# A 61-row tile split over two row ranges of the array, in a recommendation tower on one core

### What does this kernel compute?

```python
# x: 512 samples x 39 fields x 32
hidden = x
for i in range(3):
    z = einsum('bmd,bnd->bmnd', x, hidden).reshape(B, -1, D)   # 39*39, 39*100, 39*100 rows
    cur = relu(einsum('bcd,co->bod', z, Ws[i]) + bs[i][None, :, None])   # 200 outputs
    if i != 2:
        hidden, direct = cur[:, :100], cur[:, 100:]
    else:
        direct = cur
    finals.append(direct)
h = concatenate([concatenate(finals, axis=1).sum(-1), dense_ctx], axis=1)
h = maximum(h @ W_top1 + b_top1, 0)
h = maximum(h @ W_top2 + b_top2, 0)
y = h @ W_top3
```

### Which lines change?

The 61-row tile of an A or C phase now has 125 rows and 128 columns: rows 0 to 60 hold the first half of the pixels and rows 64 to 124 the second, each with its row of ones, and the weights of the tile stand in both row ranges. Its two loads (x and hidden) become four, two each. PE works on it with two high matmuls, one on rows 0 to 60 and one on rows 64 to 124, and then two low ones on the same rows; before, it went high, low, high, low on rows 0 to 60. The low matmuls now take in the row of ones too. The splits by ACT, POOL and DVE and the product by DVE are 125 x 128 in place of 61 x 256.

```diff
+E1 = 64
+XROWS = E1 + EX + 1
...
-        hx = sb("hidden_extra", [P, COLS])
+        hx = sb("hidden_extra", [P, P])
...
-            return P if q < G else EX + 1
+            return P if q < G else XROWS
...
+        def cols_of(kind, q):
+
+            return P if kind != "B" and q == G else COLS
...
-                sp.dma_start(xb[0:EX, s, J, :], bass.AP(x2_dram.tensor, last, [[row, J], [0, 2 * G], [1, COLS]])
-                             ).then_inc(xb_loaded[kind], 16)
+                for e in range(DB):
+                    src = bass.AP(x2_dram.tensor, last + e * P, [[row, J], [0, 2 * G], [1, P]])
+                    sp.dma_start(xb[E1 * e:E1 * e + EX, s, J, 0:P], src).then_inc(xb_loaded[kind], 16)
...
-                sp.dma_start(hx[0:EX, :], bass.AP(first.tensor, first.offset, [[0, J], [COLS, 2 * G], [1, COLS]])
-                             ).then_inc(hx_loaded, 16)
+                for e in range(DB):
+                    src = bass.AP(first.tensor, first.offset + e * P, [[0, J], [COLS, 2 * G], [1, P]])
+                    sp.dma_start(hx[E1 * e:E1 * e + EX, :], src).then_inc(hx_loaded, 16)
...
-                pool.tensor_tensor(zl[0:k, s, 0:n, :], full_of(*key)[0:k, 0:n, :], zh[0:k, s, 0:n, :].bitcast(f32),
+                pool.tensor_tensor(zl[0:k, s, 0:n, 0:w], full_of(*key)[0:k, 0:n, 0:w], zh[0:k, s, 0:n, 0:w].bitcast(f32),
...
-                act.activation(zh[0:k, s, 0:n, :], full_of(*key)[0:k, 0:n, :], ACT.Copy).then_inc(zh_done, 1)
+                act.activation(zh[0:k, s, 0:n, 0:w], full_of(*key)[0:k, 0:n, 0:w], ACT.Copy).then_inc(zh_done, 1)
...
-                    dve.tensor_tensor(zf[0:EX + 1, s, 0, :], xps[0:EX + 1, J, :], hx[0:EX + 1, :], ALU.mult
+                    dve.tensor_tensor(zf[0:XROWS, s, 0, 0:P], xps[0:XROWS, J, 0:P], hx[0:XROWS, :], ALU.mult
...
+                if kind != "B" and last_q:
+                    w = T0 + (LT if kind == "C" else 0) + J * G
+                    for e in range(DB):
+                        k0, k1 = E1 * e, E1 * e + EX + 1
+                        pe.matmul(acc[kind][:, e, 0:2 * UNITS], zh[k0:k1, s, 0, 0:P], weights[k0:k1, w, :],
+                                  start=False, stop=False)
+                    for e in range(DB):
+                        k0, k1 = E1 * e, E1 * e + EX + 1
+                        last = pe.matmul(acc[kind][:, e, UNITS:2 * UNITS], zl[k0:k1, s, 0, 0:P],
+                                         weights[k0:k1, w, 0:UNITS], start=False, stop=True)
+                    last.then_inc(pe_used, 1)
+                    return
...
-        tiles[p, J * G] = m * HALF + n
-    tiles[EX, J * G] = F * HALF
+        tiles[p, J * G] = tiles[E1 + p, J * G] = m * HALF + n
+    tiles[EX, J * G] = tiles[E1 + EX, J * G] = F * HALF
```

More of the change, by code:

```diff
@@ L235, in tiles_of @@
             if q == G:
-                return [(0, base + J * G, EX + 1, EX)]
+                raise ValueError("the extra tile has its own matmuls")
             return [(u, base + J * q + u, P, P) for u in range(J)]
+        def cols_of(kind, q):
+            return P if kind != "B" and q == G else COLS
         def before(o):
@@ L423, in low_part @@
                     pool.wait_ge(pe_used, n0 - SLOTS)
-                n, k = granule_tiles(kind, q), rows_of(kind, q)
-                pool.tensor_tensor(zl[0:k, s, 0:n, :], full_of(*key)[0:k, 0:n, :], zh[0:k, s, 0:n, :].bitcast(f32),
+                n, k, w = granule_tiles(kind, q), rows_of(kind, q), cols_of(kind, q)
+                pool.tensor_tensor(zl[0:k, s, 0:n, 0:w], full_of(*key)[0:k, 0:n, 0:w], zh[0:k, s, 0:n, 0:w].bitcast(f32),
                                    ALU.subtract).then_inc(low_pool, 1)
@@ L478, in spread_x @@
                 s = "AC".index(kind)
-                act.wait_ge(xb_loaded[kind], 16 * (J + 2) * (i + 1 if kind == "A" else i))
+                act.wait_ge(xb_loaded[kind], 16 * (J + 3) * (i + 1 if kind == "A" else i))
                 if kind == "C":
@@ L615, in product @@
                 if q == G:
-                    dve.wait_ge(hx_loaded, 16 * (2 * i + 1 - (i > 0) + (kind == "C" and exists("A", i))
+                    dve.wait_ge(hx_loaded, 32 * (2 * i + 1 - (i > 0) + (kind == "C" and exists("A", i))
                                                  if i < BLOCKS else 2 * BLOCKS))
-                    dve.tensor_tensor(zf[0:EX + 1, s, 0, :], xps[0:EX + 1, J, :], hx[0:EX + 1, :], ALU.mult
+                    dve.tensor_tensor(zf[0:XROWS, s, 0, 0:P], xps[0:XROWS, J, 0:P], hx[0:XROWS, :], ALU.mult
                                       ).then_inc(z_done, 1)
```

### What did one profiled run look like?

How to read it: one execution, slowest core, us unless ns; L and a number is a source line. 1 busy time by engine, 2 the same in 40 slices (tenths; PEclk the granted TensorE clock), 3 DMA queues, 4 the chain that set the end, 5 groups by cost and what they waited for, 6 DMA issues and landing times.

```text
span 2787.3 us, 52170 instructions
## 1 busy us (share of the span) xinstructions
PE 2669.7 (96%) x17732; PEld 2608.8 (94%) x17732; DVE 1964.8 (70%) x2721; ACT 1522.3 (55%) x2261; POOL 2156.6 (77%) x1376
## 2 busy tenths in 40 slices
PE   0599999999999999999999999999999999999998
PEld 0499999999999999999999999999999999999996
DVE  3377777776777777777777677777777777767772
ACT  2355555555655555555555555555565555555552
POOL 6488888877888888877888888887787777777771
PEclk9899999999999999999999999999999999999999
DMA  4454444445544444445544444444554444444430
GB/s 126 115 134 123 122 118 122 127 109 133 133 112 125 124 115 125 120 120 125 132 127 113 124 126 111 127 124 114 129 133 119 118 119 127 112 121 125 110 107 23
DMA packets 420310, 332.34 MB, mean 119 GB/s; under 512 B 209462, under 2 KB 336630, under 8 KB 419939
## 3 DMA queue, kind: packets, MB, share of 16 engines
q1 hardware_dynamic: 415055, 326.44, 45.1%
q0 software_dynamic: 4992, 2.57, 0.6%
HBM read 306.96 MB, written 21.89 MB: 118 GB/s over the span
## 4 chain that ended last, share of the span: by engine, by line
PE 94%; DMA 2%; SPq 1%; issue 1%; POOL 1%; DVE 1%; ACT 0%; POOLq 0%; DVEq 0%; ACTq 0%
PE acc_C L730 29%; PE acc_A L730 28%; PE acc_C L732 13%; PE acc_A L732 13%; PE acc_B L730 7%; PE acc_B L732 3%; DMA x_shifted<-w_swapped 1%; POOL z_low L425 1%; SPq L281 1%; DVE weights L576 0%; DMA x_repeated<-w 0%; PE acc_B L757 0%; PE acc_C L752 0%; PE x_spread L752 0%; DMA x_three_times<-x_transposed_dram 0%
## 5 line engine op out<-in xcount | busy, mean ns | idle before, releaser
L425 POOL TENSOR_TENSOR z_low<-z_full,z_high 128x768 fp32r<-128x768 f32 (+3 forms) x1216 | 1999.4, 1670 | 560.4 <-ACT z_high L459 556.8
L459 ACT ACTIVATE z_high<-z_full 128x768 fp32r<-128x768 f32 (+3 forms) x1216 | 934.0, 777 | 727.0 <-PE acc_C L732 319.3
L730 PE MATMUL acc_C<-weights,z_high 128*128 128x400 f32 (+1 forms) x3968 | 1184.4, 365 | 4.8 <-DVE z_low L643 4.8
L730 PE MATMUL acc_A<-weights,z_high 128*128 128x400 f32 (+1 forms) x3968 | 1179.9, 364 | 6.5 <-ACT z_high L459 4.4
L732 PE MATMUL acc_A<-weights,z_low 128*128 128x200 f32 (+1 forms) x3968 | 1011.6, 255 | 0.0
L732 PE MATMUL acc_C<-weights,z_low 128*128 128x200 f32 (+1 forms) x3968 | 1010.9, 255 | 0.0
L630 DVE TENSOR_TENSOR z_full<-x_spread,hidden_repeated 128x768 f32<-128x768 f32 x896 | 824.1, 947 | 259.1 <-issue 202.7
L730 PEld LDWEIGHTS acc_C<-weights,z_high 128*128 128x128 f32 (+1 forms) x3968 | 744.5, 188 | 27.7 <-issue 27.6
L730 PEld LDWEIGHTS acc_A<-weights,z_high 128*128 128x128 f32 (+1 forms) x3968 | 745.2, 188 | 18.8 <-issue 12.6
L732 PEld LDWEIGHTS acc_A<-weights,z_low 128*128 128x128 f32 (+1 forms) x3968 | 758.3, 191 | 0.0
L732 PEld LDWEIGHTS acc_C<-weights,z_low 128*128 128x128 f32 (+1 forms) x3968 | 757.5, 191 | 0.0
(11 more groups left out here) (56 smaller groups left out, 548.6 us busy)
## 6 DMA issues: line engine op xcount, KB each, us to landing
hidden_repeated<-hidden_dram_B SPq DMA_DIRECT2D x320, 240.0 KB
hidden_repeated<-hidden_dram_A SPq DMA_DIRECT2D x320, 240.0 KB
x_shifted<-x_transposed_dram SPq DMA_DIRECT2D x192, 273.0 KB
x_repeated<-x_transposed_dram SPq DMA_DIRECT2D x384, 120.0 KB
hidden_dram_B<-hidden_transposed SPq DMA_DIRECT2D x256, 32.0 KB
hidden_dram_A<-hidden_transposed SPq DMA_DIRECT2D x256, 32.0 KB
x_repeated<-x_transposed_dram SPq DMA_DIRECT2D x128, 60.0 KB
x_three_times<-x_transposed_dram SPq DMA_DIRECT2D x192, 39.0 KB
```

The costliest lines, as they stand in the source:

```text
L425: pool.tensor_tensor(zl[0:k, s, 0:n, :], full_of(*key)[0:k, 0:n, :], zh[0:k, s, 0:n, :].bitcast(f32), ALU.subtract).then_inc(low_pool, 1)
L459: act.activation(zh[0:k, s, 0:n, :], full_of(*key)[0:k, 0:n, :], ACT.Copy).then_inc(zh_done, 1)
L730: pe.matmul(acc[kind][:, e, 0:2 * UNITS], high, weights[0:k_high, w, :], start=(q == 0 and u == 0), stop=False)
```

### What were the times without the change?

| what | before |
|---|---|
| median of 3 runs | 2790.28 us (2790.17 to 2791.04) |
| profiled execution | 2789.08 us |
| its span in the profile | 2787.3 us |
| PE busy | 2669.7 us, 96% |
| PEld busy | 2608.8 us, 94% |
| POOL busy | 2156.6 us, 77% |
| DVE busy | 1964.8 us, 70% |
| ACT busy | 1522.3 us, 55% |
| granted TensorE clock, mean | 0.995 of full speed |

### What was predicted before the run?

The prediction took PE to bound the kernel, its chain covering 94% of the span. A gain of 0.19 us in each of 128 61-row tiles, 24 us, took 2790 to 2766 us; the range was 2750 to 2787 us.

### Did it help?

Change in run time: -0.28%.

| what | before | after |
|---|---|---|
| median of 13 runs each | 2790.27 us | 2781.50 us (2777.51 to 2789.59) |
| ratio, 95% interval | | 0.9972 (0.9964 to 0.9981) |
| profiled execution | 2789.08 us | 2784.73 us |
| its span | 2787.3 us | 2782.7 us |
| PE busy | 2669.7 us, 96% | 2648.0 us, 95% |

The kernel became faster by 8.8 us, 0.3%. The forecast of 2766 us named the side and its range holds the time, but it asked for 24 us. Two things lie under the 8.8: a gain larger than forecast, and a loss that the forecast had put off the path.

A forecast was written before the change was run, and what follows sets the result against it.

The forecast's parts named there:

- PE sets the time: Whole kernel: the chain that ended last lies on PE for 94% of the span; POOL is next at 77%.
- a whole pair vanishes: 61-row tile, best case: one high and low matmul pair disappears, 0.29 us each time, 37 us in all.
- 0.19 us taken: 61-row tile, 128 times: the gain chosen for the forecast, 24 us in all, giving 2766 us.
- the lower bound: 61-row tile: four weight loads of about 0.11 us go one by one; gain 0.15 us, 19 us in all.
- The change keeps both switches between row heights: Both ends of the 61-row tile: wide gaps remain as the array changes row height; pairs there take 0.37 and 0.39 us.
- One more load in each of two places, and narrower splits: Loads and splits of the 61-row tile: should stay off the path, with POOL, busiest of the others, at 77%.
- Strongest way to slower: 61-row tile: row-group changes drain the array, about 0.09 us, three more times per tile, 35 us; chance of slower 0.11.

### Why was the prediction right on the side and wrong on the size?

The change made the kernel faster, from 2790.27 to 2781.50 us, 8.8 us where 24 were forecast. Two steps were off: the gain of the matrix engine (PE) was larger than forecast, about 36 us, and the loads, which the forecast put off the path, took back most of it. The main cause of the small gain is this loss of about 24 us: SP, which issues the loads one after another, got four more of them per block, about 3.0 us, and in the two blocks ahead of each new chunk of 128 samples it had no room for them. With the loads of the second half left out the changed kernel took 2757.19 us; with only these loads cut in halves, and PE as before, the old kernel took 2813.85 us, 23.6 us more than it did.

- *PE sets the time, so a faster tile shows in the time.* Right in the steady blocks: each went from 41.15 to 40.59 us.
- *The two halves of the pixels, on different rows and into different banks, run at once; the gain per tile lies between 0.15 us, if the weight loads go one by one, and 0.29 us, if a whole pair vanishes; 0.19 us taken.* The mechanism was right and its size too small. The loads to different rows go at once as the matmuls do, and the tile went from 0.76 to 0.47 us: 0.29 us, 128 times, 37 us. With both halves put back on the same rows, in the kernel without the second loads, the tile took 0.76 us again and the kernel 2789.39 us in place of 2757.19. The 0.11 us that the lower bound took for a load was the distance between two starts; the loads last 0.18 to 0.19 us. The Trainium skill says, in "TensorEngine Tiling (Array Packing)", Key Properties, that different tiles of the array can load weights and multiply in parallel; the 0.47 us agree.
- *The change keeps both switches between row heights.* Right: the gaps into and out of the tile are 0.19 and 0.18 us, as before, in place of 0.09 in steady work. The Trainium skill says, in "TensorEngine Tiling (Array Packing)", Key Properties, that a change of tiling mode drains the array; these gaps agree with it.
- *One more load in each of two places, and narrower splits, should stay off the path.* This step failed. The narrower splits did stay off it. The loads did not: the forecast looked at the busy shares of the compute engines, POOL's 77% as the highest, and never at the queue of SP, which has no such share. In a block that also stores x for the next chunk, a round of SP (its issues for one block) took 44.4 us before, 3.2 us longer than the 41.15 us block of PE that it feeds; over two such blocks SP's lead on PE just covered that. With 48.2 us against 40.59 it no longer does: `hidden_repeated` lands late, DVE waits up to 10.7 us for it, and PE starves. The loss at the three boundaries between chunks grew from 1.9 to 27 us.
- *Strongest way to slower: each change between row groups drains the array, 2825 us.* It did not happen; the two high matmuls start together and take 0.45 us for both.

About 16 us of the loss are waits of PE (27.5 us, against 11.3 before, without the three long ones for the first B phases). The mean granted clock fell from 0.995 to 0.991 of full speed, which over 2782.7 us is, as an estimate, another 11 us: after a wait of 3.5 us a pair of matmuls took 0.55 us in place of 0.29, until the clock came back some 6 us later.

Left open: the runs leave out or add the issue and the transfer of a load together. That the issue is what counts rests on the trace: in the filled blocks SP's issues follow almost without a gap, the DMA engines are no busier than before (a share of 0.48 and 0.50 over two such blocks, 0.51 and 0.53 before), and late loads landed 2.8 to 4.0 us after their issue, no later than the 4.1 us of one in the kernel with the second loads left out. A load that is issued elsewhere was not tried.

### What carries over to other kernels?

Here two matmuls of 61 rows, one on rows 0 to 60 and one on rows 64 to 124, which write different banks, cost what one did: look for such pairs where tiles are cut short. Whether the banks must differ was not tried. But before a DMA is split, add up the issue times of its queue over the fullest block, not over the mean one, and set them against the block of the engine that it feeds. A late load can cost more than the wait: after four of the waits at the boundaries, of 1.9 to 3.8 us, PE ran some 3 to 6 us at its lower clock, though after one of 2.1 us it did not. So a gain of many small pieces can be eaten in a few places.

### What did the runs show of the hardware?

A DMA of half the width takes SP the same time to issue: 0.77 us for 60 rows of 256 columns and 0.77 to 0.78 us for 60 rows of 128. Weight loads for different rows of the array overlapped as the matmuls did: each pair of loads was done in 0.19 us, the time of one. With both halves on the same rows the two pairs took 0.29 and 0.37 us. In the timeline, two neighbouring equal matmuls stand in one row with "x2" whether they run at once (0.45 us) or one behind the other (0.63 us); the duration tells which.
